# A selective-scan layer on eight cores: small operations of ScalarE and VectorE in other slots of a tile, and a chunk's last placement in two halves

## The chip, the cores and the metric

The kernel runs on the 8 NeuronCores of one Trainium2 chip. Each core runs the same program on its own four sequences of x, with no exchange between cores. The metric is the device time of the slowest core, in microseconds.

## The reference, cut to what matters

x has shape (32, 512, 256). The layer adds a selective scan (256 channels, 64 states each) and then a small feed-forward network:

```python
def ssm(x, ln_w, ln_b, w_xproj, w_dt, b_dt, A_log, Dp, w_out):      # x is layer-normed already
    xn = layernorm(x) * ln_w + ln_b
    proj = xn @ w_xproj                                             # dtr (64), B (64), C (64)
    delta = softplus(dtr @ w_dt + b_dt)
    A = -exp(A_log)                                                 # (256, 64)
    def step(h, (dt, bt, xt, ct)):
        h = exp(dt[..., None] * A) * h + (dt * xt)[..., None] * bt[:, None, :]
        return h, einsum('bdn,bn->bd', h, ct)
    y = scan(step, 0, (delta, B, xn, C))
    return (y + x * Dp) @ w_out

def ffn(x, Win, bin_, W1, b1, W2, b2, Wout, bout):
    s = x @ Win + bin_                                              # (tokens, 64)
    h = relu(s[..., None] * W1 + b1)                                # (tokens, 64, 16)
    return (einsum('btmh,mh->btm', h, W2) + b2) @ Wout + bout

x = x + ssm(layernorm(x), ...)
x = x + ffn(layernorm(x), ...)
```

## The kernel before, in words

**Tiles, chunks, units.** A core has 2048 tokens, cut into 16 tiles of 128 tokens and each tile into two chunks of 64. The state of a chunk is a tensor of 128 partitions (64 states times 2 halves of the channels) by 128 channels by 65 columns, in two buffers (`state[:, k]`); column 0 takes what the chunk before left. A chunk is scanned in 8 units of 16 channels each, so a tile has 16 units, which the code counts as slots 0 to 15 (`UNITS * k + s`).

**One unit.** TensorE multiplies delta (as three bf16 parts) by A into PSUM (`exponent`, L572), ScalarE takes exp of it into one of four buffers (`decay`, L783), and VectorE runs the recurrence over 16 channels and 64 steps in one instruction (L973, "scan"). For the *next* chunk TensorE fills 8 time steps of B times (delta x) into PSUM at a time (`scan_input`, L591) and ScalarE places them into the other state buffer (`place_input`, L770). So a scan of a new chunk needs all eight placements of that chunk. `y_sum` (L630) multiplies the chunk before by C, in eight pieces.

**The order of the work is written out by hand.** Each engine runs the same loop over tiles and slots and waits for semaphores. The small operations hang in slots by the table of numbers at the top (L79 to L95): at `slot` an engine does them after its own work of that unit. The loop of tile `r` prepares tile `r + 3` (`LEAD`; normalise, transpose, project), works on the softplus and delta of tile `r + 2` (`OLD`), scans tile `r`, and finishes tiles `r - 1` and `r - 2` (output projection, feed-forward). In loops 13 to 15 the parts of `LEAD` fall away, in 14 and 15 those of `OLD` too; the feed-forward part begins with loop 2.

**What the change touches, in the order of a tile:**

- `stats_of_x` (VectorE, L1055): part 0 is bn_stats (L1059), part 1 bn_aggr and a sum (L1062, L1064), part 2 a reciprocal and a scale (L1068, L1070), each part in its slot of `STATS_X`. POOL's `root_of_x` uses them late in the tile.
- `DELTA_FIRST`: ScalarE's cast of delta to bf16 (L849). POOL then makes the rest (`rest_of_delta`: L380, L383, L385).
- `SCALE_X`: ScalarE scales the transposed x into xn (L862, twice) and xd = x Dp (L866, twice). TensorE's projection needs xn only; `turn_y` of chunk 1 (L617, slot 10) waits for all four.
- The placement of a chunk's last unit: ScalarE does it in slots 0 and 8; scan 0 or 8 waits for it.
- `DX_REST`: VectorE's subtraction dx minus its bf16 part (L1024) out of `proj_ps`. TensorE's projection (slot 13) waits for it, since it writes the same PSUM; POOL's `rest_of_dx` (L391, L393) uses it.
- `B_REST`: VectorE's subtraction of b minus its bf16 part (L1047). It waits for ScalarE's cast of b (L875), which stands in ScalarE's slot 13 behind dtr (L870) and C (L872), which wait for TensorE's projection (L685, L687) in its slot 13.

**Others that the text names.** `copy_y` (VectorE, L989) stands before the scan of slots 0 and 8; TensorE's first `y_sum` of the chunk, in its slot 1 or 9, waits for it. `y_out` (VectorE, L1104, slot 11) waits for TensorE's L748 and for POOL's x1 + bias (L1207). POOL's order in a tile is: the root and normalisation of x1 (L1176, L350), `softplus_sum` (L366 to L373), carry (L1131, after scans 0 to 3), `rest_of_delta`, carry (after 4 to 7), L1207, `rest_of_dx`, carry, `root_of_x` (L1161, L1165), carry. Scan 8 needs the first of these carries, scan 12 the second. SP issues the loads and stores; its order is not changed.

```python
                        before, kb, sb = slot_before(st, k, s)
                        if is_chunk(2 * before.r + kb + 1) and not first_chunk(before, kb):
                            place_input(before, kb, sb, input_ps)
...
                if slot == (B_REST if r >= 0 else PROJECT):
                    dve.wait_ge(*st.of(b_cast, LEAD, 1))
```

Of the kernel before, what the change touches and what calls it, by code (L numbers as in the profile page):

```python
# [23 lines left out]
ACT = mybir.ActivationFunctionType  # L24
# [26 lines left out]
def build(nc, x, per_row, x_proj, dt_proj, out_proj, bout, out, NS, M, INNER):  # L51
# [26 lines left out]

    FIRST_STATS_X, STATS_X, NORM_X, TURN_X, SCALE_X = 0, (5, 6, 7), 2, 7, 8  # L79
    REST_U = 1  # L80
    PROJECT, B_REST, B_MIDDLE, B_LAST, SUM_DT, TAKE_T = 13, 13, 15, 15, 15, 15

    EXP_T, SUM_U, LN_U, RECIP_U, TURN_DX_FIRST, TURN_DX = 0, 1, 2, 3, 4, 9
    DX_REST, DELTA_FIRST = 9, 8
    FIRST_INPUTS = (15,15,15,15,15,15,15,15)

    Y_TURN, PLACE_C = 2, 4
    MIX, ADD_X = (13, 14), (13, 14, 15)

# [3 lines left out]

    TURN_X1, COPY_X1, SUM_S, HIDDEN = 4, 4, 5, (5, 6, 7, 8)
    SUM_G, BIAS_G, SUM_F, ADD_X1 = (9, 10), 10, 12, 11  # L95
    assert H2 * NS == P and RANK + NS == P and H2 * M == P and UC * TC == 1024

    ctx = ExitStack()
    with ctx:
# [105 lines left out]
        input_filled = sig("input_filled", 16)  # L205
        input_placed = sig("input_placed", 16)
        first_placed = [sig(f"first_placed{p}", 0) for p in range(2)]
        scanned = sig("scanned", 16)
# [348 lines left out]
        def _(pe):  # L557
# [3 lines left out]
            def exponent(st, k, s):  # L561

                pe.wait_ge(*st.of(decay_made, 0, 8 * k + s - (1 if last_chunk(st, k) and s > 0 else 0)))
                if last_chunk(st, k) and s == 1:
                    pe.wait_ge(*st.of(input_placed, 0, UNITS))
                if st.r == 0 and k == 0 and s == 0:
# [9 lines left out]
            def scan_input(st, k, s):  # L576
# [3 lines left out]
                if first_chunk(st, k):  # L580
                    if s >= 2:
                        pe.wait_ge(first_placed[s % 2].handle, s // 2)
                else:
                    if 2 * st.r + k == 0 and s == 0:
                        pe.wait_ge(first_placed[1].handle, UNITS // 2)
                    pe.wait_ge(*st.of(input_placed, 0, 8 * k + s))
                if s == 0:
                    pe.wait_ge(*st.of(rows_loaded[kn], k))
# [164 lines left out]
        def _(act):  # L753
# [10 lines left out]
            def place_input(st, k, s, filled):  # L764
# [3 lines left out]
                if s == UNITS - 1 and not first_chunk(st, k):  # L768
                    act.wait_ge(*st.of(carried, 0, 2 * k + 2))
                act.activation(state[:, (k + 1) % 2, :, 1 + 2 * G * s:1 + 2 * G * (s + 1)],  # L770
                               filled[:, :].rearrange("p (t d) -> p d t", t=2 * G),
                               ACT.Copy)\
                   .then_inc(first_placed[0].handle if first_chunk(st, k) else input_placed.handle, 1)

# [63 lines left out]
            def prepare(st, slot):  # L838
# [16 lines left out]
                if not is_tile(st.r + LEAD):  # L855
                    return
                if slot == SCALE_X:
                    act.wait_ge(*st.of(x_turned, LEAD))
                    act.wait_ge(*st.of(softplus_steps, LEAD - 2))
                    act.wait_ge(*st.of(z_made, -1, 0))  # L860
                    for h in range(H2):
                        act.activation(xn_t[:, (st.r + LEAD) % 2, h, :], tr_ps[:, (2 + h) * P:(3 + h) * P],  # L862
                                       ACT.Identity, bias=by_half[:, 1, h:h + 1], scale=by_half[:, 0, h:h + 1])\
                           .then_inc(x_scaled.handle, 1)
                    for h in range(H2):
                        act.activation(xd_t[:, (st.r + LEAD) % RING, h, :], tr_ps[:, h * P:(h + 1) * P],  # L866
# [42 lines left out]
        def _(dve):  # L909
# [45 lines left out]
            def step(st):  # L955
                r = st.r
                for k in range(2):
                    for s in range(UNITS):
# [3 lines left out]
                        if is_chunk(2 * r + k):  # L962
# [3 lines left out]
                            if s == 0:  # L966
                                for placed in first_placed if 2 * r + k == 0 else ():
                                    dve.wait_ge(placed.handle, UNITS // 2)
                                dve.wait_ge(*st.of(input_placed, 0, 8 * k))
                            if s % 4 == 0:  # L970
                                dve.wait_ge(*st.of(carried, 0, 2 * k + 1 + s // 4))
# [307 lines left out]
```

## Time and profile before

| | us |
|---|---|
| median of 3 runs | 758.75 (757.39 to 758.78) |
| the profiled execution, its own time | 757.1 |
| its span, slowest core (4) | 755.3 |
| spans of the eight cores | 750.2 to 755.3 |
| VectorE busy | 695.3 (92%) |
| TensorE busy | 657.1 (87%) |
| ScalarE busy | 653.9 (87%) |
| POOL busy | 562.8 (75%) |
| the 256 scans | 615.9, mean 2.431 |

The busy times are shares of the whole span. The first scan starts at 49.92 us, the last ends at 735.24, and 18 us of output work follow. The records of two instructions that follow each other directly on VectorE or ScalarE overlap by some 0.08 us, so the time that one costs is read from start to start. Times in the text are from the start of the span.

### The profile page before, as it was taken

Reading aid. Unit: us, or ns where it says so; the run is one execution under the profiler, and the core shown is the slowest. Engines: PE = TensorE matmul, PEld = TensorE weight load, DVE = VectorE, ACT = ScalarE, POOL = GpSimd, SP = SyncE. Lnnn points to the kernel's source line nnn. Section 1 sums busy time; section 2 is a strip of 40 time slices with the busy share of each in tenths; the row PEclk is TensorE's granted clock in tenths of the full one; section 3 lists DMA queues with packets and bytes.
Section 4 is the critical chain, followed back from the end, with each engine's and each line's share of the span. In section 5 each row is a group of like instructions: output and inputs, shape, how many; then the busy total and the mean of one; then the engine's idle time right before and its main releaser. Section 6 shows DMA issues by size and latency. Waiting matters only on the chain.

```text
span 755.3 us, 16971 instructions; the slowest of 8 cores (750.2 to 755.3 us)
## 1 busy us (share of the span) xinstructions
PE 657.1 (87%) x6560; PEld 344.3 (46%) x6560; DVE 695.3 (92%) x599; ACT 653.9 (87%) x990; POOL 562.8 (75%) x310
## 2 busy tenths in 40 slices
PE   2456989899898999999899989989898999899896
PEld 2313435454454545444454545445454544444365
DVE  7369999999999999999999999999999999989991
ACT  3468998999999999998989999998999999798933
POOL 8729879797988889797988979798897959601110
PEclk9997999999999999999999999999999999999999
DMA  3522222222222222222222122222221222121000
GB/s 90 116 73 74 53 72 57 58 68 59 78 51 78 60 64 62 66 71 50 78 61 69 56 67 69 54 81 56 71 64 52 67 57 75 39 72 39 25 16 15
DMA packets 72510, 46.95 MB, mean 62 GB/s; under 512 B 56421, under 2 KB 63014, under 8 KB 72358
## 3 DMA queue, kind: packets, MB, share of 16 engines
q1 hardware_dynamic: 70634, 44.03, 21.3%
q10 hardware_dynamic: 1348, 1.25, 0.6%
q8 instruction: 52, 0.85, 0.5%
q0 software_dynamic: 448, 0.59, 0.4%
q14 instruction: 28, 0.23, 0.1%
HBM read 34.11 MB, written 11.73 MB: 61 GB/s over the span
## 4 chain that ended last, share of the span: by engine, by line
DVE 42%; issue 18%; POOL 16%; PE 10%; ACT 10%; DMA 2%; ACTq 1%; DVEq 0%; POOLq 0%
DVE state L973 35%; POOL sp_t L380 4%; POOL delta_parts_sb L385 4%; ACT decay L783 4%; PE y_ps L630 4%; POOL delta_parts_sb L383 4%; POOL state L1131 3%; ACT hidden L903 2%; PE input_ps L591 2%; PE exponent_ps L572 2%; ACT state L770 1%; DMA dx_rows<-dx_parts 1%; POOL dx_rows L1155 1%; DVE sp_c L359 1%; DMA dx_parts<-dx_parts_sb 1%
## 5 line engine op out<-in xcount | busy, mean ns | idle before, releaser
L973 DVE TENSOR_TENSOR_SCAN state<-decay,state 128x1040 f32<-128x1040 f32 x256 | 615.9, 2431 | 10.9 <-ACT decay L783 7.5
L770 ACT ACTIVATE state<-input_ps 128x1024 f32<-128x1024 f32 x248 | 277.3, 1118 | 43.7 <-PE input_ps L591 39.9
L630 PE MATMUL y_ps<-state,c_cols 128*32 128x128 f32 x3968 | 280.8, 411 | 26.4 <-DVE y_tok L989 23.3
L783 ACT ACTIVATE decay<-exponent_ps 128x1024 f32<-128x1024 f32 x252 | 262.2, 1040 | 4.9 <-PE exponent_ps L572 4.3
L572 PE MATMUL exponent_ps<-delta_rows,a_rows 128*128 128x256 bf16 x1008 | 154.6, 276 | 33.6 <-ACT decay L783 32.1
L630 PEld LDWEIGHTS y_ps<-state,c_cols 128*32 128x32 f32 x3968 | 124.3, 119 | 111.5 <-issue 79.8
L591 PE MATMUL input_ps<-dx_rows,b_rows 128*128 128x512 bf16 x504 | 155.0, 390 | 2.0 <-ACT state L770 1.5
L1131 POOL COPY state<-state 128x64 f32<-128x64 f32 x56 | 96.0, 1715 | 74.9 <-DVE state L973 74.9
L572 PEld LDWEIGHTS exponent_ps<-delta_rows,a_rows 128*128 128x128 bf16 x1008 | 87.0, 98 | 108.5 <-ACT decay L783 85.1
L591 PEld LDWEIGHTS input_ps<-dx_rows,b_rows 128*128 128x128 bf16 x504 | 29.2, 98 | 111.9 <-issue 83.5
L350 POOL TENSOR_SCALAR x_ln<-x,moments,rstd 128x256 f32<-128x256 f32 x14 | 67.4, 4813 | 1.5
L366 POOL TENSOR_TENSOR sp_c<-sp_c,sp_r 128x256 f32<-128x256 f32 x14 | 34.5, 2466 | 38.0 <-ACT sp_r L817 38.0
L903 ACT ACTIVATE hidden<-post_ps,hidden_bias,per_row_sb 128x128 f32<-128x128 f32 x120 | 50.1, 496 | 5.2 <-PE post_ps L731 4.8
L393 POOL TENSOR_TENSOR dx_parts_sb<-dx_tok,dx_parts_sb 128x256 bf16<-128x256 f32 x15 | 39.3, 2622 | 1.2
L385 POOL TENSOR_TENSOR delta_parts_sb<-sp_t,delta_parts_sb 128x256 bf16<-128x256 f32 x15 | 38.5, 2567 | 1.2
L380 POOL TENSOR_TENSOR sp_t<-sp_t,delta_parts_sb 128x256 f32<-128x256 f32 x15 | 34.8, 2323 | 4.1 <-ACT delta_parts_sb L849 4.1
L371 POOL TENSOR_TENSOR sp_t<-sp_t,sp_c 128x256 f32<-128x256 f32 x14 | 36.9, 2637 | 1.1
L373 POOL TENSOR_TENSOR sp_e<-sp_t,xn_t 128x256 f32<-128x256 f32 x14 | 36.8, 2628 | 1.1
L368 POOL TENSOR_TENSOR sp_c<-sp_ln,sp_c 128x256 f32<-128x256 f32 x14 | 36.8, 2628 | 1.1
L1161 POOL TENSOR_TENSOR rstd<-rstd,minus_half 128x2 f32<-128x2 f32 x16 | 21.3, 1334 | 18.3 <-DVE rstd L1070 18.3
L1165 POOL TENSOR_SCALAR root_diag<-ident,rstd 128x128 f32<-128x128 f32 x16 | 33.3, 2082 | 1.6
L383 POOL CAST delta_parts_sb<-sp_t 128x256 bf16<-128x256 f32 x15 | 32.2, 2146 | 1.0
(129 smaller groups left out, 571.3 us busy)
## 6 DMA issues: line engine op xcount, KB each, us to landing
b_rows<-b_parts SPq DMA_DIRECT2D x128, 72.0 KB
delta_rows<-delta_parts SPq DMA_DIRECT2D x256, 36.0 KB
dx_rows<-dx_parts SPq DMA_DIRECT2D x124, 72.0 KB
b_parts<-b_parts_sb SPq DMA_DIRECT2D x64, 48.0 KB, 1.9
delta_parts<-delta_parts_sb SPq DMA_DIRECT2D x32, 96.0 KB, 2.2
dx_parts<-dx_parts_sb SPq DMA_DIRECT2D x60, 48.0 KB, 2.0
x_in<-in_x SPq DMA_DIRECT2D x16, 128.0 KB, 2.3
x_res<-in_x SPq DMA_DIRECT2D x16, 128.0 KB, 2.2
```

The source lines that it names most:

```text
L350: eng.tensor_scalar(dst[:, :], src[:, :], moments[:, n, 0:1], rstd[:, n, 1:2], ALU.subtract, ALU.mult).then_inc(signal.handle, 1)
L380: eng.tensor_tensor(sp_t[:, :, :], sp_t[:, :, :], delta_parts[:, 0, :, :], ALU.subtract)\
L383: eng.tensor_copy(delta_parts[:, 1, :, :], sp_t[:, :, :]).then_inc(delta_rest.handle, 1)
L385: eng.tensor_tensor(delta_parts[:, 2, :, :], sp_t[:, :, :], delta_parts[:, 1, :, :], ALU.subtract)\
L572: last = mm(exponent_of(st, k, s)[:, (q % 4) * G * TC:(q % 4 + 1) * G * TC], a_rows[:, q, :], delta_rows[:, s // 4, :, q % (QD // 2), :], ...
L591: last = mm(filled[:, n * 512:(n + 1) * 512], b_rows[:, kn, q, :], dx_rows[:, kn, :, q, :], start=True, stop=True)
L630: last = mm(y_ps[32 * g:32 * g + 32, 0:P], c_cols[:, kp, t, :], state[:, kp, :, 1 + G * (2 * s + n) + g], start=(s == 0 and n == 0), stop= ...
L770: act.activation(state[:, (k + 1) % 2, :, 1 + 2 * G * s:1 + 2 * G * (s + 1)], filled[:, :].rearrange("p (t d) -> p d t", t=2 * G), ACT.Copy)\
L783: act.activation(decay[:, s % 4, :, 1:W], exponent_of(st, k, s)[:, :].rearrange("p (d t) -> p d t", t=TC), ACT.Exp).then_inc(decay_made.ha ...
L903: act.activation(hidden[:, n, :], post[:, 0:P], ACT.Relu, bias=hidden_bias[:, n:n + 1], scale=by_pair[:, 0, n:n + 1]).then_inc(hidden_made ...
L973: dve.tensor_tensor_scan(stretch, decay[:, s % 4, :, :].rearrange("p d t -> p (d t)"), stretch, 0.0, ALU.mult, ALU.add).then_inc(scanned.h ...
L1131: pool.tensor_copy(dst, state[:, k, ch, W - 1]).then_inc(carried.handle, 1)
```

## The change

Seven numbers of the table move, one placement is cut in two, and a semaphore of its own counts the second half.

```diff
-    FIRST_STATS_X, STATS_X, NORM_X, TURN_X, SCALE_X = 0, (5, 6, 7), 2, 7, 8
+    FIRST_STATS_X, STATS_X, NORM_X, TURN_X, SCALE_XN, SCALE_XD = 0, (6,6,8), 2, 7, 8, 9
...
-    PROJECT, B_REST, B_MIDDLE, B_LAST, SUM_DT, TAKE_T = 13, 13, 15, 15, 15, 15
+    PROJECT, B_REST, B_MIDDLE, B_LAST, SUM_DT, TAKE_T = 13, 12, 15, 15, 15, 15
...
-    DX_REST, DELTA_FIRST = 9, 8
+    DX_REST, DELTA_FIRST = 11, 7
...
+        rest_placed = sig("rest_placed", 2)
...
                 pe.wait_ge(*st.of(decay_made, 0, 8 * k + s - (1 if last_chunk(st, k) and s > 0 else 0)))
                 if last_chunk(st, k) and s == 1:
-                    pe.wait_ge(*st.of(input_placed, 0, UNITS))
+                    pe.wait_ge(*st.of(rest_placed, 0, 1))
...
                     pe.wait_ge(*st.of(input_placed, 0, 8 * k + s))
+                    if s == 0:
+                        pe.wait_ge(*st.of(rest_placed, 0, k))
...
-                act.activation(state[:, (k + 1) % 2, :, 1 + 2 * G * s:1 + 2 * G * (s + 1)],
-                               filled[:, :].rearrange("p (t d) -> p d t", t=2 * G),
-                               ACT.Copy)\
-                   .then_inc(first_placed[0].handle if first_chunk(st, k) else input_placed.handle, 1)
+                placed = first_placed[0] if first_chunk(st, k) else input_placed
+                parts = 2 if s == UNITS - 1 else 1
+                for part in range(parts):
+                    ch = slice(part * (P // parts), (part + 1) * (P // parts))
+                    act.activation(state[:, (k + 1) % 2, ch, 1 + 2 * G * s:1 + 2 * G * (s + 1)],
+                                   filled[:, :].rearrange("p (t d) -> p d t", t=2 * G)[:, ch, :],
+                                   ACT.Copy).then_inc((rest_placed if part else placed).handle, 1)
...
-                if slot == SCALE_X:
+                if slot == SCALE_XN:
                     act.wait_ge(*st.of(x_turned, LEAD))
                     act.wait_ge(*st.of(softplus_steps, LEAD - 2))
-                    act.wait_ge(*st.of(z_made, -1, 0))
...
+                if slot == SCALE_XD:
+                    act.wait_ge(*st.of(z_made, -1, 0))
...
                                 dve.wait_ge(*st.of(input_placed, 0, 8 * k))
+                            if s == UNITS // 2:
+                                dve.wait_ge(*st.of(rest_placed, 0, k))
```

The statistics of x stand in slots 6 (parts 0 and 1) and 8 (part 2) in place of 5, 6 and 7. Scans 0 to 3 of a chunk (the first 64 channels) wait for the first half of the last placement, scans 4 to 7 for the second too.

VectorE's order in a tile of the middle, from the scans of slots 3 to 5 up to the x1 sum of slot 13, before (the scan is the row `state<-decay,state`):

```order
L973 SCALAR_TENSOR_TENSOR state<-decay,state 128x1040 x2
L1059 BN_STATS stats<-x_in 128x6
L973 SCALAR_TENSOR_TENSOR state<-decay,state 128x1040
L1062 BN_AGGR moments<-stats 128x2
L1064 TENSOR_SCALAR rstd<-moments 128x1
L973 SCALAR_TENSOR_TENSOR state<-decay,state 128x1040
L1068 RECIPROCAL x_rec<-rstd 128x1
L1070 TENSOR_SCALAR rstd<-x_rec,moments 128x1
L989 COPY y_tok<-y_ps 128x128
L973 SCALAR_TENSOR_TENSOR state<-decay,state 128x1040 x2
L1024 TENSOR_TENSOR dx_tok<-proj_ps,dx_parts_sb 128x256
```

and on from there:

```order
L973 SCALAR_TENSOR_TENSOR state<-decay,state 128x1040 x2
L1004 TENSOR_TENSOR z_t<-tr_ps,xd_t 128x2x64
L1104 TENSOR_TENSOR y_out<-post_ps,x 128x256
L973 SCALAR_TENSOR_TENSOR state<-decay,state 128x1040 x2
L1047 TENSOR_TENSOR b_tok<-proj_ps,b_parts_sb 128x64
L1078 TENSOR_TENSOR x<-post_ps,x_res 128x256
```

The same stretch in the changed kernel (its lines are 9 further down):

```order
L982 SCALAR_TENSOR_TENSOR state<-decay,state 128x1040 x3
L1068 BN_STATS stats<-x_in 128x6
L1071 BN_AGGR moments<-stats 128x2
L1073 TENSOR_SCALAR rstd<-moments 128x1
L982 SCALAR_TENSOR_TENSOR state<-decay,state 128x1040
L998 COPY y_tok<-y_ps 128x128
L982 SCALAR_TENSOR_TENSOR state<-decay,state 128x1040
L1077 RECIPROCAL x_rec<-rstd 128x1
L1079 TENSOR_SCALAR rstd<-x_rec,moments 128x1
```

```order
L982 SCALAR_TENSOR_TENSOR state<-decay,state 128x1040 x3
L1013 TENSOR_TENSOR z_t<-tr_ps,xd_t 128x2x64
L1033 TENSOR_TENSOR dx_tok<-proj_ps,dx_parts_sb 128x256
L1113 TENSOR_TENSOR y_out<-post_ps,x 128x256
L982 SCALAR_TENSOR_TENSOR state<-decay,state 128x1040
L1056 TENSOR_TENSOR b_tok<-proj_ps,b_parts_sb 128x64
L982 SCALAR_TENSOR_TENSOR state<-decay,state 128x1040
L1087 TENSOR_TENSOR x<-post_ps,x_res 128x256
```

copy_y now follows scan 7 directly, dx's rest has gone behind scan 11 and in front of y_out, and b's rest stands between scans 12 and 13.

ScalarE's slots 7 to 10 of such a tile, before:

```order
L783 ACTIVATE decay<-exponent_ps 128x16x64
L770 ACTIVATE state<-input_ps 128x128x8
L903 ACTIVATE hidden<-post_ps,hidden_bias,per_row_sb 128x128 x2
L783 ACTIVATE decay<-exponent_ps 128x16x64
L770 ACTIVATE state<-input_ps 128x128x8
L849 ACTIVATE delta_parts_sb<-sp_t 128x256
L862 ACTIVATE xn_t<-tr_ps,per_row_sb 128x128 x2
L866 ACTIVATE xd_t<-tr_ps,per_row_sb 128x128 x2
L903 ACTIVATE hidden<-post_ps,hidden_bias,per_row_sb 128x128 x2
L783 ACTIVATE decay<-exponent_ps 128x16x64
L770 ACTIVATE state<-input_ps 128x128x8
L853 ACTIVATE dx_parts_sb<-proj_ps 128x2x128
```

and in the changed kernel:

```order
L789 ACTIVATE decay<-exponent_ps 128x16x64
L777 ACTIVATE state<-input_ps 128x128x8
L855 ACTIVATE delta_parts_sb<-sp_t 128x256
L910 ACTIVATE hidden<-post_ps,hidden_bias,per_row_sb 128x128 x2
L789 ACTIVATE decay<-exponent_ps 128x16x64
L777 ACTIVATE state<-input_ps 128x64x8 x2
L867 ACTIVATE xn_t<-tr_ps,per_row_sb 128x128 x2
L910 ACTIVATE hidden<-post_ps,hidden_bias,per_row_sb 128x128 x2
L789 ACTIVATE decay<-exponent_ps 128x16x64
L777 ACTIVATE state<-input_ps 128x128x8
L859 ACTIVATE dx_parts_sb<-proj_ps 128x2x128
L873 ACTIVATE xd_t<-tr_ps,per_row_sb 128x128 x2
```

delta's cast stands a slot earlier, xd a slot later behind dx's cast, and the placement of slot 8 is two instructions.

## Rows read from the trace of the kernel before

**Rows 1.** The chain that ended last: its shares by engine.
```profile
DVE 42%; issue 18%; POOL 16%; PE 10%; ACT 10%; DMA 2%; ACTq 1%; DVEq 0%; POOLq 0%
```
**Rows 2.** Waits of VectorE, 100 to 690 us: who for whom, total, times, longest.
```profile
DVE y_out L1104 <- issue: 7.6, 11, 0.7
DVE state L973 <- ACT decay L783: 6.4, 14, 0.7
```
**Rows 3.** Timeline of VectorE in tile 8: start, length, instruction, [idle before <-releaser].
```profile
412.78 0.15 DVE L1062 BATCH_NORM_AGGREGATE moments<-stats 128x2 f32<-128x6 f32 x1
...
413.03 2.53 DVE L973 TENSOR_TENSOR_SCAN state<-decay,state 128x1040 f32<-128x1040 f32 x1
...
415.78 0.28 DVE L989 COPY y_tok<-y_ps 128x128 f32<-128x128 f32 x1
...
418.74 2.32 DVE L973 TENSOR_TENSOR_SCAN state<-decay,state 128x1040 f32<-128x1040 f32 x1 [0.45 <-ACT decay L783]
420.99 0.40 DVE L1024 TENSOR_TENSOR dx_tok<-proj_ps,dx_parts_sb 128x256 f32<-128x256 f32 x1
...
427.47 4.96 DVE L973 TENSOR_TENSOR_SCAN state<-decay,state 128x1040 f32<-128x1040 f32 x2
432.36 0.19 DVE L1047 TENSOR_TENSOR b_tok<-proj_ps,b_parts_sb 128x64 f32<-128x64 f32 x1
...
432.80 2.31 DVE L973 TENSOR_TENSOR_SCAN state<-decay,state 128x1040 f32<-128x1040 f32 x1
```
**Rows 4.** Timeline of POOL in tile 8.
```profile
410.75 2.63 POOL L373 TENSOR_TENSOR sp_e<-sp_t,xn_t 128x256 f32<-128x256 f32 x1
...
415.97 2.79 POOL L380 TENSOR_TENSOR sp_t<-sp_t,delta_parts_sb 128x256 f32<-128x256 f32 x1 [0.31 <-ACT delta_parts_sb L849]
...
426.32 0.72 POOL L1207 TENSOR_TENSOR x<-x,bout_sb 128x256 f32<-128x256 f32 x1
...
427.46 2.79 POOL L393 TENSOR_TENSOR dx_parts_sb<-dx_tok,dx_parts_sb 128x256 bf16<-128x256 f32 x1
```
**Rows 5.** Timeline of ScalarE in tile 8.
```profile
415.46 0.43 ACT L849 ACTIVATE delta_parts_sb<-sp_t 128x256 bf16<-128x256 f32 x1
...
416.44 0.66 ACT L866 ACTIVATE xd_t<-tr_ps,per_row_sb 128x128 f32<-128x128 f32 x2
...
417.62 1.09 ACT L783 ACTIVATE decay<-exponent_ps 128x1024 f32<-128x1024 f32 x1
...
430.20 0.28 ACT L875 ACTIVATE b_parts_sb<-proj_ps 128x128 bf16<-128x128 f32 x1
```
**Rows 6.** Timeline of TensorE in tile 8.
```profile
416.16 1.12 PE L630 MATMUL y_ps<-state,c_cols 128*32 128x128 f32 x16 [0.88 <-DVE y_tok L989]
...
417.96 0.66 PE L742 MATMUL post_ps<-hidden,w_diag 128*64 128x128 f32 x8
418.77 0.61 PE L572 MATMUL exponent_ps<-delta_rows,a_rows 128*128 128x256 bf16 x4
...
428.61 0.56 PE L687 MATMUL proj_ps<-x_proj_sb,xn_t 128*128 128x64 f32 x4
```
**Rows 7.** Timeline of VectorE in tile 0, statistics back to back.
```profile
52.17 0.40 DVE L1059 BATCH_NORM_STATS2 stats<-x_in 128x6 f32<-128x256 f32 x1
...
52.82 0.15 DVE L1064 TENSOR_SCALAR rstd<-moments 128x1 f32<-128x1 f32 x1
```
**Rows 8.** Timelines of ScalarE, TensorE and VectorE in tile 1.
```profile
116.58 1.03 ACT L783 ACTIVATE decay<-exponent_ps 128x1024 f32<-128x1024 f32 x1
...
126.29 0.28 ACT L875 ACTIVATE b_parts_sb<-proj_ps 128x128 bf16<-128x128 f32 x1
...
117.67 0.61 PE L572 MATMUL exponent_ps<-delta_rows,a_rows 128*128 128x256 bf16 x4
...
123.35 4.97 DVE L973 TENSOR_TENSOR_SCAN state<-decay,state 128x1040 f32<-128x1040 f32 x2
```
**Rows 9.** Timeline of VectorE in tile 15.
```profile
715.81 2.32 DVE L973 TENSOR_TENSOR_SCAN state<-decay,state 128x1040 f32<-128x1040 f32 x1 [1.13 <-issue]
```

More of the change, by code:

```diff
@@ L76, in build @@
     C_RING = 4
-    FIRST_STATS_X, STATS_X, NORM_X, TURN_X, SCALE_X = 0, (5, 6, 7), 2, 7, 8
+    FIRST_STATS_X, STATS_X, NORM_X, TURN_X, SCALE_XN, SCALE_XD = 0, (6,6,8), 2, 7, 8, 9
     REST_U = 1
-    PROJECT, B_REST, B_MIDDLE, B_LAST, SUM_DT, TAKE_T = 13, 13, 15, 15, 15, 15
+    PROJECT, B_REST, B_MIDDLE, B_LAST, SUM_DT, TAKE_T = 13, 12, 15, 15, 15, 15
     EXP_T, SUM_U, LN_U, RECIP_U, TURN_DX_FIRST, TURN_DX = 0, 1, 2, 3, 4, 9
-    DX_REST, DELTA_FIRST = 9, 8
+    DX_REST, DELTA_FIRST = 11, 7
     FIRST_INPUTS = (15,15,15,15,15,15,15,15)
     Y_TURN, PLACE_C = 2, 4
-    MIX, ADD_X = (13, 14), (13, 14, 15)
+    MIX, ADD_X = (13,14), (13,14,15)
     LAST_Y_PARTS, LAST_Y_SUM = 2, (8, 11)
     LAST_Y, LAST_MIX, LAST_TILE = 4, 6, {7: (0, 1), 8: (2, 3), 10: (4, 5)}
-    TURN_X1, COPY_X1, SUM_S, HIDDEN = 4, 4, 5, (5, 6, 7, 8)
-    SUM_G, BIAS_G, SUM_F, ADD_X1 = (9, 10), 10, 12, 11
+    TURN_X1, COPY_X1, SUM_S, HIDDEN = 4, 4, 5, (5,6,7,8)
+    SUM_G, BIAS_G, SUM_F, ADD_X1 = (9,10), 10, 12, 11
     assert H2 * NS == P and RANK + NS == P and H2 * M == P and UC * TC == 1024
```

## The prediction

> **What bounds the kernel.** I read the chain of waits first: most of it lies on VectorE, and POOL holds 16% though POOL computes nothing that the scans read at once [rows 1]. Then VectorE's waits in the steady part: 7.6 us in 11 waits before y_out and 6.4 us in 14 waits of a scan for its decay, so about 0.69 and 0.46 us a tile [rows 2]. There is little else to gain there. Then one tile of the middle, on four engines, in order of time [rows 3 to 6]. Each tile from 2 to 11 has the same pattern. I count units 0 to 15 of a tile as in the code: copy_y at 415.78 stands before scan 8.
>
> Three things are to be seen there.
> 1. ScalarE and TensorE lead VectorE by about a us only. TensorE stops at unit 9 until VectorE has copied y (idle 0.88, [rows 6]); from exponent(10) at 418.77 on it shows no idle time in the timeline up to the projection's end at 429.17 (428.61 + 0.56). ScalarE then casts b from 430.20 to 430.48 [rows 5].
> 2. A POOL operation that is issued while a scan runs ends some 0.5 us after that scan does, and the next scan takes that much longer. The op issued at 410.75 ends at 413.38, and the scan at 413.03, issued meanwhile, takes 2.53 instead of 2.31; the pair from 427.47 takes 4.96 with the POOL op of 427.46 to 430.25 between them (two clean scans, whose records overlap by 0.08, take 4.54) [rows 3, 4]. So a gap between scans costs the larger of VectorE's own small work and about 0.42 us (of POOL's pending op, counted from 0.08 before the scan's end).
> 3. y_out, the operation just before the scan of 427.47 [rows 3], waits for POOL's bias of x1, which ends at 427.04 [rows 4].
>
> **The change, part by part** (steady tile, against the times of the rows).
>
> *Statistics.* Before, bn_stats after scan 5 (0.40 long [rows 7], 0.32 to the next start) lay beside a POOL op that cost the gap its 0.48 anyway, so removing it gives nothing. The second part, 0.25 us from 412.78 to 413.03 [rows 3], lay in the gap after scan 6, beside a POOL op too: scan 7 in effect began at 413.25 (413.03 + 2.53 - 2.31). Now both stand there: three operations that depend on one another. In the start they took 52.17 to 52.82, and 0.07 more until the next instruction [rows 7]: 0.72 us. Scan 7 begins at 412.78 + 0.72 = 413.50, **0.25 us later**. The third part (0.30 us: scan 7 is over at 413.03 + 2.53 - 0.08 = 415.48, copy_y starts at 415.78 [rows 3]) leaves the place ahead of copy_y: **0.30 earlier**. Together copy_y moves by 0.05 earlier, or up to 0.08 later if POOL's next op, the carry, now comes in ahead of scan 7. I take 0. The third part now lies after scan 8, where POOL's pending op costs 0.42 anyhow.
>
> *ScalarE.* delta's first part (0.30 start to start) goes from unit 8 to 7, xd (0.50 for its two, 416.44 to 416.94) from 8 to 9. decay(9), at 417.62 before [rows 5], loses 0.80 ahead of it and keeps the 0.30 of unit 7. The halved placement adds a start: a 1024-wide decay takes 1.09 us, delta's 256-wide cast 0.43 [rows 5], so 0.86 ns an element and 0.21 fixed, of which 0.13 overlaps with the next (0.43 long, 0.30 from start to start): **+0.1 us**, with 0 and 0.2 as its bounds. decay(9) so starts 0.4 us earlier, at 417.2, and is done at 418.3. The wait of 0.45 before scan 9 [rows 3] **goes**.
>
> *What that is worth.* The row shows VectorE idle 0.45 us before scan 9; but POOL's op of 415.97, held during scan 8, ran in this very gap and ended at 418.76 [rows 4]. With the gap closed it runs in front of scan 9 all the same. Scan 9 starts some 0.1 us earlier, not 0.45. The Trainium skill, page "SBUF — State Buffer", section "Who interferes with whom", has the rule that speaks against the change here: VectorE, with two inputs from SBUF, and GpSimd exclude each other for a whole instruction. By the waits alone both idle times of a tile would come back, 1.1 us in 11 tiles, 12 us in all; by the rule nearly none of the 0.45. The trace is on the rule's side, with its scans of 2.53 against 2.31.
>
> *dx's rest*, 0.40 us long and 0.31 to the next start [rows 3], goes from unit 9 to 11. Before it lay beside a POOL cast (0.3). After scan 11 it lies in y_out's wait. **0**, and y_out comes 0.2 to 0.4 us earlier: POOL's chain to the bias (three ops on delta, the carry) starts with delta's cast, for which the op of 415.97 had waited 0.31 [rows 4], and which now comes a unit sooner. TensorE's projection at unit 13 now waits for dx's rest: done at about 426.8, wanted at 428.0; covered by 1.2 us. POOL's own two ops on dx start when it is done, at 426.8 against 426.99.
>
> *b's rest.* It goes from unit 13 to 12, and is read only after ScalarE's cast of b (unit 13 of ScalarE, behind TensorE's projection). That cast ends at 430.48 [rows 5]; scan 12 of 427.47 is over at 429.79. So VectorE **waits**, with scans 13 to 15 behind it and nobody else's work to fill in. How early can the cast be? TensorE's y sum is tied to copy_y (unmoved). After it TensorE works through to 417.96 + 0.66 = 418.62 [rows 6], where exponent(10) had waited until 418.77. So 0.15 to 0.22 us is all it can gain; I take 0.18: cast done 430.30, b's rest 430.33, scan 13 at 430.44, the next instruction 2.24 later, x1's sum 0.33 (0.44 less b's rest of 0.11): scan 14 at 433.01, against 432.80 before [rows 3]. **+0.2 us in each of tiles 2 to 11, +2.0.** Bounds: -0.1 if the cast comes 0.5 earlier, +0.7 if xd delays TensorE there too.
>
> *Tiles 0 and 1* have no feed-forward work on TensorE. There exponent(11) at 117.67 starts right as decay(10), issued at 116.58, is done [rows 8]. xd's 0.5 now stands before decay(10): TensorE and the cast of b (126.57) slip by 0.5, to 127.07. Scan 12 of 123.35 was over at 125.66 [rows 8]. Scan 13 begins at 127.21, scan 14 at 129.78; before it was 123.35 + 4.97 - 0.08 + 0.44 = 128.68 (0.44 from 432.36 to 432.80, b's rest and x1's sum [rows 3]). **+1.1 each, +2.2.** Bounds +0.6 and +1.6.
>
> *Tile 12* has no statistics; its scans reach unit 12 sooner and the cast does not: +0.2 as the others and as much again, +0.4. *Tiles 13 to 15* have no b. In 14 and 15 scan 8 waits 1.1 us for the last placement [rows 9]; half of that placement is 0.55 less. But the decays behind it lead by little, so I count 0.2 in tile 15, 0 in 14, and 0.3 in 13, where y_out comes earlier: -0.5.
>
> The start: ScalarE's xd now stands behind dx's cast, but the first placement waits for a DMA. 0.
>
> Sum: 2.0 + 2.2 + 0.4 - 0.5 = **+4.1 us**. The profiled execution took 757.1; the three runs are 757.39, 758.75 and 758.78, so the four average 758.0. Forecast 758.0 + 4.1 = **762.1 us**. A change within 0.2% (1.5 us) can't be told from none.
>
> **The rivals.**
> - *The cast of b is in time, and it is faster.* The point from which this decides is 429.9 for the cast's end: scan 12 then ends at about 429.5, POOL's pending op costs 0.42 in any case, and b's rest hides under it. Scan 14 begins at 432.5, 0.3 earlier than before; ten tiles give -3.0, and with tiles 13 to 15 -3.5: 754.5 us. For it: y_out's and decay's waits do go, and ScalarE is 0.4 earlier at unit 9. Against it: TensorE has no idle time left between 418.77 and the projection.
> - *Both idle times come back whole*: -12, 746 us. The 2.53 and the 4.96 speak against it.
> - *Nothing to be measured*: the wait for b is 0.2 shorter and tiles 0 and 1 lose half of what I count: within 1.5 us of 758.
> - *xd delays TensorE in every tile*, as in tiles 0 and 1: turn_y (unit 10) waits for xd and exponent(11) for decay(10). +0.7 in ten tiles and the rest as above: 767 us. Against it: TensorE has eight small matmuls of w2 there, of 0.66, that cover it.
>
> **How the numbers follow.** Forecast (slower by 2 to 7 us) 0.47; faster through b 0.21; both idle times back 0.04; nothing measurable 0.16; xd in every tile 0.12. So faster by over 0.2%: 0.25; within: 0.16; slower: 0.59. The range leaves out the 746 and most of the 767: 754.5 to 766.5. The likeliest case alone: 760 to 765.
>
> **What would show it.** Right: VectorE idle 0.6 to 0.9 us before b's rest in tiles 2 to 11 and over 1 us in tiles 0 and 1, released by ScalarE's cast; no idle before scan 9 but a longer scan 9 or 8; y_out's wait under 0.3; two placements of 0.6 in place of the last. Wrong: b's rest without a wait, copy_y after scan 7 over 0.2 us from where it was, or tiles 0 and 1 no longer than before.

## The result, and the profile after

The changed kernel takes 761.81 us (median of 14 runs, 759.7 to 763.67) against 758.76 us of the kernel before (14 runs, 756.85 to 760.84): a ratio of 1.0044, 95% interval 1.0032 to 1.0055, so slower by 3.3 us by that ratio (2.4 to 4.2; the medians differ by 3.05). All these runs are in the same state of the chip. Forecast: 762.1.

The profiled execution took 759.7 us, its slowest core (core 6) 757.9; of before it was core 4 with 755.3. First the chain that ended last:
```profile
DVE 47%; PE 22%; issue 15%; ACT 10%; POOL 4%; DMA 2%; ACTq 1%; DVEq 0%; POOLq 0%
```
POOL's 16% [rows 1] have shrunk to 4%. Then VectorE's waits from 100 to 690 us (who for whom, total, times, longest):
```profile
DVE b_tok L1056 <- ACT b_parts_sb L882: 13.5, 12, 1.4
DVE state L982 <- ACT decay L789: 1.1, 3, 0.7
DVE y_out L1113 <- PE post_ps L751: 0.5, 1, 0.5
```
The two waits that stood here before (7.6 and 6.4 us, [rows 2]) are gone but for 1.6 us, and one of 13.5 us has come. Were waits the measure, the kernel would be the same; it is slower, and the tile says where. VectorE in tile 8, core 6 (start, length, instruction, idle time before it):
```profile
416.98 0.40 DVE L1068 BATCH_NORM_STATS2 stats<-x_in 128x6 f32<-128x256 f32 x1
...
417.70 2.31 DVE L982 TENSOR_TENSOR_SCAN state<-decay,state 128x1040 f32<-128x1040 f32 x1
419.93 0.26 DVE L998 COPY y_tok<-y_ps 128x128 f32<-128x128 f32 x1
420.12 2.54 DVE L982 TENSOR_TENSOR_SCAN state<-decay,state 128x1040 f32<-128x1040 f32 x1
...
422.88 7.23 DVE L982 TENSOR_TENSOR_SCAN state<-decay,state 128x1040 f32<-128x1040 f32 x3
...
430.72 0.42 DVE L1113 TENSOR_TENSOR y_out<-post_ps,x 128x256 f32<-128x256 f32 x1
431.06 2.31 DVE L982 TENSOR_TENSOR_SCAN state<-decay,state 128x1040 f32<-128x1040 f32 x1
434.46 0.22 DVE L1056 TENSOR_TENSOR b_tok<-proj_ps,b_parts_sb 128x64 f32<-128x64 f32 x1 [1.08 <-ACT b_parts_sb L882]
434.60 2.31 DVE L982 TENSOR_TENSOR_SCAN state<-decay,state 128x1040 f32<-128x1040 f32 x1
...
437.14 2.31 DVE L982 TENSOR_TENSOR_SCAN state<-decay,state 128x1040 f32<-128x1040 f32 x1
```
The same tile on ScalarE: decay(9), xd, and the cast of b:
```profile
418.96 1.21 ACT L777 ACTIVATE state<-input_ps 128x512 f32<-128x512 f32 x2
...
421.32 1.15 ACT L789 ACTIVATE decay<-exponent_ps 128x1024 f32<-128x1024 f32 x1
...
423.45 0.77 ACT L873 ACTIVATE xd_t<-tr_ps,per_row_sb 128x128 f32<-128x128 f32 x2
...
434.14 0.28 ACT L882 ACTIVATE b_parts_sb<-proj_ps 128x128 bf16<-128x128 f32 x1
```
And on POOL:
```profile
417.53 0.30 POOL L1140 COPY state<-state 128x64 f32<-128x64 f32 x1
417.78 2.70 POOL L381 TENSOR_TENSOR sp_t<-sp_t,delta_parts_sb 128x256 f32<-128x256 f32 x1
...
427.89 2.74 POOL L1216 TENSOR_TENSOR x<-x,bout_sb 128x256 f32<-128x256 f32 x1
```
Count from copy_y, which is at 415.78 before and at 419.93 now. Scan 9 comes 2.96 after it before [rows 3] and 2.95 now, although its wait of 0.45 is gone: scan 8 is 0.23 longer, and the third part of the statistics, moved into this gap, takes the rest. Scan 12 comes 11.69 after it before and 11.13 now: 0.56 earlier. y_out's wait is gone, which before was 0.69:
```profile
427.13 0.42 DVE L1104 TENSOR_TENSOR y_out<-post_ps,x 128x256 f32<-128x256 f32 x1 [0.69 <-issue]
```
The cast of b starts 14.42 after it before [rows 5] and 14.21 now, 0.21 earlier. It ends at 434.42, scan 12 at 433.37, so 1.08 us are idle, and scan 14 comes 17.21 after copy_y where it was 17.02 [rows 3]: 0.19 later.

By stages, from the starts of each tile's scan 0 in the timelines (us a tile; the mean of tiles 2 to 11):

| kernel, core | 0 | 1 | 2 to 11 | 12 | 13 | 14 | 15 |
|---|---|---|---|---|---|---|---|
| before, 4 (slowest) | 42.60 | 41.65 | 43.44 | 43.36 | 42.49 | 41.10 | 39.69 |
| before, 3 | 42.73 | 42.73 | 43.14 | 43.15 | 42.55 | 40.26 | 39.69 |
| changed, 6 (slowest) | 43.83 | 43.20 | 43.57 | 43.42 | 41.93 | 40.23 | 39.49 |

From core 4 to core 6: +1.2, +1.6, +1.3 in ten tiles, +0.1, -0.6, -0.9, -0.2, and 0.2 in the start and the tail: +2.6, the difference of the spans.

The table also shows what I had not looked at: the kernel before does not run alike on its cores. Seven cores take 43.13 to 43.31 us in tiles 2 to 11, and the slowest 43.44. (One of the seven, core 5, takes 43.4 in five of the tiles and 43.1 to 43.3 in the others.) In the changed kernel all eight take 43.54 to 43.59. Around scan 8 of tile 8, core 3 of before, on POOL:
```profile
412.20 0.67 POOL L380 TENSOR_TENSOR sp_t<-sp_t,delta_parts_sb 128x256 f32<-128x256 f32 x1
412.93 2.30 POOL L383 CAST delta_parts_sb<-sp_t 128x256 bf16<-128x256 f32 x1
```
and on VectorE:
```profile
412.42 5.00 DVE L973 TENSOR_TENSOR_SCAN state<-decay,state 128x1040 f32<-128x1040 f32 x2
...
422.94 0.43 DVE L1104 TENSOR_TENSOR y_out<-post_ps,x 128x256 f32<-128x256 f32 x1 [0.43 <-PE post_ps L748]
```
There POOL's operation starts 0.22 us ahead of scan 8 and takes 0.67. On core 4 it starts at 415.97 [rows 4], 0.01 ahead of scan 8, and takes 2.79. With POOL one operation ahead, scan 9 follows without a wait, y_out waits 0.43, and the tile is 0.3 us shorter. The other tiles and cores agree: wherever in tiles 2 to 11 the operation starts 0.13 to 0.25 us ahead of scan 8 it takes 0.67 to 0.70, and wherever it starts between 0.02 ahead and 0.04 behind it takes 2.75 to 2.80 (on core 5 once 0.06 ahead, and 0.69).

### The profile page after: what moved, and what is told of

Same layout as the page of the kernel before. It is cut to its first block, busy times and chain, and to the rows that moved or that the text cites. A ratio compares the mean times of both kernels' runs of the same rounds, so it can differ in the third digit from the quotient of the medians.

```text
span 757.9 us, 17003 instructions; the slowest of 8 cores (755.5 to 757.9 us)
## 1 busy us (share of the span) xinstructions
PE 659.4 (87%) x6560; PEld 345.5 (46%) x6560; DVE 695.4 (92%) x599; ACT 654.1 (86%) x1021; POOL 529.1 (70%) x310
## 4 chain that ended last, share of the span: by engine, by line
DVE 47%; PE 22%; issue 15%; ACT 10%; POOL 4%; DMA 2%; ACTq 1%; DVEq 0%; POOLq 0%
DVE state L982 40%; PE y_ps L633 9%; PE input_ps L594 5%; ACT decay L789 4%; PE exponent_ps L573 3%; PE post_ps L745 2%; ACT state L777 1%; ACT c_cols L840 1%; ACT hidden L910 1%; DMA dx_rows<-dx_parts 1%; POOL dx_rows L1164 1%; DVE sp_c L360 1%; DVE x_ln L1049 1%; DVE stats L1091 1%; DMA dx_parts<-dx_parts_sb 1%
## 5 line engine op out<-in xcount | busy, mean ns | idle before, releaser
L777 ACT ACTIVATE state<-input_ps 128x1024 f32<-128x1024 f32 (+1 forms) x279 | 280.5, 1023 | 46.7 <-PE input_ps L594 44.5
L1140 POOL COPY state<-state 128x64 f32<-128x64 f32 x56 | 51.3, 916 | 101.2 <-DVE state L982 101.2
L367 POOL TENSOR_TENSOR sp_c<-sp_c,sp_r 128x256 f32<-128x256 f32 x14 | 33.7, 2406 | 38.5 <-ACT sp_r L823 38.5
L1174 POOL TENSOR_SCALAR root_diag<-ident,rstd 128x128 f32<-128x128 f32 x16 | 36.1, 2258 | 1.6
L1216 POOL TENSOR_TENSOR x<-x,bout_sb 128x256 f32<-128x256 f32 x15 | 35.1, 2341 | 0.5 <-DVE x_ln L351 0.5
L394 POOL TENSOR_TENSOR dx_parts_sb<-dx_tok,dx_parts_sb 128x256 bf16<-128x256 f32 x15 | 34.1, 2276 | 1.2
```

The costliest lines, as they stand in the source:

```text
L777: act.activation(state[:, (k + 1) % 2, ch, 1 + 2 * G * s:1 + 2 * G * (s + 1)], filled[:, :].rearrange("p (t d) -> p d t", t=2 * G)[:, ch, ...
L1140: pool.tensor_copy(dst, state[:, k, ch, W - 1]).then_inc(carried.handle, 1)
```

## The experiments

Each ratio is to the kernel before, run beside it. "Version 1" is the kernel of experiment 1, the changed kernel with b's rest in slot 13. Each kernel was profiled once. "Steady" is the mean of tiles 2 to 11, worked out from each trace; where it isn't said otherwise all eight cores lie within 0.05 us of it. Times "after copy_y" that name no tile are means of the same ten tiles.

**1. The changed kernel with b's rest back in slot 13.**
```diff
-    PROJECT, B_REST, ... = 13, 12, ...
+    PROJECT, B_REST, ... = 13, 13, ...
```


> The changed kernel with b's rest back in slot 13. Theory (VectorE's wait for ScalarE's cast of b is the loss): the 1.08 us wait before b's rest goes, POOL's pending op costs 0.42 in that gap all the same, and b's rest costs its 0.11 behind scan 13 instead of 0.14 behind scan 12. A tile of the middle falls from 43.56 us to about 42.8 to 43.0, tiles 0 and 1 by 0.9 each: some 8 us less than the changed kernel, so about 5 us below the kernel before. Rival (the wait for b only fills time that VectorE would spend waiting for TensorE or ScalarE a slot later): the idle time reappears before y_out, x1's sum or a decay, the tile stays above 43.4, and the time is within 2 us of the changed kernel.

752.6 us, ratio 0.9924 with its 95% interval [0.9902, 0.9947]: faster than both kernels. Steady 42.87, tiles 0 and 1 at 42.8 and 42.2, tile 12 at 42.7; tiles 13 to 15 as in the changed kernel. So, with the rest of the change in place, the new slot of b's rest costs 9.2 us, 0.7 in each steady tile. All of VectorE's waits from 100 to 690 us:
```profile
DVE state L982 <- ACT decay L789: 0.9, 2, 0.7
DVE x L1087 <- PE post_ps L718: 0.6, 2, 0.3
DVE y_out L1113 <- PE post_ps L751: 0.5, 1, 0.5
DVE state L982 <- ACT state L777: 0.2, 1, 0.2
```
The end of tile 8 on VectorE:
```profile
426.65 4.96 DVE L982 TENSOR_TENSOR_SCAN state<-decay,state 128x1040 f32<-128x1040 f32 x2
431.53 0.19 DVE L1056 TENSOR_TENSOR b_tok<-proj_ps,b_parts_sb 128x64 f32<-128x64 f32 x1
431.69 0.43 DVE L1087 TENSOR_TENSOR x<-post_ps,x_res 128x256 f32<-128x256 f32 x1
432.03 2.31 DVE L982 TENSOR_TENSOR_SCAN state<-decay,state 128x1040 f32<-128x1040 f32 x1
```
Scan 13 is not 1.08 us earlier for nothing: the pair takes 4.96 with POOL's dx operation (426.75, 2.68 long) beside it, where the changed kernel had a clean 2.31 on each side of the wait. Scan 12 to scan 14 takes 5.38 here and 6.08 there, so of the 1.08 only 0.7 comes back. POOL need not be what takes the rest, for x1's sum also waits for TensorE's output projection:
```profile
431.06 0.59 PE L718 MATMUL post_ps<-out_proj_sb,z_t 128*128 128x256 f32 x2
```
It ends at 431.65 and x1's sum starts at 431.69, so scan 14 could hardly have come sooner with POOL idle. The two bounds lie within 0.05 us of each other here; experiment 5 tells them apart.

**2. The kernel before with nothing but b's rest in slot 12.** The same edit on the kernel before.

> The kernel before with only b's rest moved from slot 13 to 12. Theory: VectorE waits for the cast of b, as in the changed kernel, and nothing else of the change is there to lengthen or shorten it: +0.3 to +0.5 us a tile in tiles 0 to 12, so +4 to +6 us over the kernel before. Rival (the loss comes from xd behind decay(9) and from the three statistics in one gap): under 0.1 us a tile, no more than 1 us in all.

766.11 us, 1.0097 [1.0069, 1.0126]; steady 43.85 to 43.98. VectorE's longest waits from 100 to 690 us, on core 7:
```profile
DVE b_tok L1047 <- ACT b_parts_sb L875: 10.8, 12, 2.0
DVE y_out L1104 <- issue: 6.9, 10, 0.7
DVE state L973 <- ACT decay L783: 6.3, 12, 0.8
```
The two old waits stay beside the new one. The move costs 7.3 us here, more than the 4 to 6 I gave it; no core is left in the shorter pattern.

**3. The changed kernel with xd back in slot 8.**
```diff
-    ..., SCALE_XN, SCALE_XD = ..., 8, 9
+    ..., SCALE_XN, SCALE_XD = ..., 8, 8
```


> The changed kernel with xd back in slot 8 behind xn. Theory: xd in slot 9 delays the cast of b only where TensorE has no feed-forward work, so tiles 0 and 1 get 0.3 to 0.5 us each back; in the tiles of the middle xd again stands before decay(9), exponent(10) starts 0.3 later, the cast of b with it, and each of ten tiles is 0.2 to 0.4 us longer: +2 us in all. Rival (xd in slot 9 delays TensorE in every tile): every tile 0.2 to 0.5 us shorter, -3 to -6 us.

766.8 us, 1.0119 [1.0098, 1.014], 5 us above the changed kernel; steady 43.90 to 44.07. In the steady tiles it is as expected, only larger: the cast of b starts 14.6 to 14.7 us after copy_y and not 14.2, and the tile is 0.3 to 0.5 longer. In tile 0 the cast of b starts 0.9 us sooner on core 6 (35.4 us after scan 0 and not 36.3) and the tile is 43.08; but other cores take 42.9 to 43.9. In tile 1 of core 6, decay(10) is issued 0.8 us sooner and the cast of b comes at the same place, 34.8 us after scan 0: ScalarE waits 0.93 us for TensorE's scan inputs instead, and TensorE's y sum stands ahead of those. So it is on six cores; on cores 3 and 4 the cast comes at 33.7 and the tile takes 42.4. What I had said of xd holds in tile 0 on some cores, and in tile 1 on two at most.

**4. The kernel before with xd alone in slot 9.**

> The kernel before with only xd moved from slot 8 to 9. Theory (a gap before a scan that a POOL op fills is worth nothing): the wait of scan 9 for its decay goes on the core that had it, the tile becomes 0 to 0.3 us shorter there and stays at 43.15 us on the cores that had no such wait; tiles 0 and 1 do not get longer, since nobody waits for the cast of b in slot 13. -2 to 0 us. Rival (the idle time of rows 2 is worth what it says): -0.45 us a tile on a core with that wait, and -5 us in all.

757.28 us, 0.9992 [0.9979, 1.0004]: no difference that shows. Yet steady is 43.12 to 43.15 on every core; the pattern of 43.44 is on none. With nothing else moved into the gap, scan 9 comes 2.76 to 2.80 after copy_y and has no wait; on core 4 of before it was 2.98.

**5. Version 1 with the statistics in slots 5, 6, 7.**

> The changed kernel with b's rest in slot 13 (as in e1_b13) and the statistics back in slots 5, 6 and 7. Theory (a gap costs the larger of VectorE's small work and POOL's pending op): the gap after scan 6 becomes 0.25 us shorter, copy_y moves 0.30 later, the gap after scan 8 keeps its 0.3 to 0.42 through POOL's op. A tile of 42.86 us becomes 42.9 to 43.0, so +0.5 to +1.5 us over e1_b13, and POOL's op after the carry again comes close to scan 8. Rival (only the sum of VectorE's work counts): no change, within 0.03 us a tile.

753.12 us, 0.9945 [0.9929, 0.996]; steady 42.93, 0.07 more than version 1, which is what copy_y moves (20.95 after scan 0 here, 20.89 there). Behind copy_y this order is the faster one on VectorE: scan 9 comes 2.60 after it and not 2.95, scan 12 10.92 and not 11.13. Nothing of that is left at scan 14, which comes 16.54 after it, in version 1 16.52. The list of waits has a line of 2.9 us that version 1 has with 0.6:
```profile
DVE x L1087 <- PE post_ps L718: 2.9, 12, 0.5
```
and in tile 8:
```profile
431.54 0.42 DVE L1087 TENSOR_TENSOR x<-post_ps,x_res 128x256 f32<-128x256 f32 x1 [0.20 <-PE post_ps L718]
```
x1's sum waits for TensorE's output projection, which ends 16.16 after copy_y, in version 1 16.14. The rival of experiment 1 had named such a wait, but as one that takes nearly the whole gain; it takes only what VectorE gains beyond it.

**6. Version 1 with the last placement in one piece** (`place_input`, and the three waits for `rest_placed`, as before).

> As e1_b13, with the last placement of a chunk in one piece. Theory: in the tiles of the middle its end comes 0.1 us after the wish of scan 8 at most, 0 to 0.1 us a tile; tiles 13 to 15, where scan 8 waits for the placement, lose the 1.0 us or so that they have gained: +1 to +2 us over e1_b13 in all. Rival (the halves cost ScalarE 0.1 us a chunk and give nothing): 0.05 to 0.1 us less a tile, and tiles 13 to 15 unchanged, -1 us.

756.41 us, 0.9983 [0.997, 0.9996]; steady 43.06, 0.20 more, against 0 to 0.1 expected. Tiles 0 and 1 lose some 0.6 and 0.7 on the average of the cores, which I had not expected; tiles 13 to 15 lose 0.1, 0 and 0.2, not 1.0 together. The place is scan 0, not scan 8. VectorE at the start of tile 9:
```profile
440.68 0.29 DVE L994 COPY y_tok<-y_ps 128x128 f32<-128x128 f32 x1
441.09 4.56 DVE L978 TENSOR_TENSOR_SCAN state<-decay,state 128x1040 f32<-128x1040 f32 x2
```
ScalarE at the same time:
```profile
439.92 1.08 ACT L775 ACTIVATE state<-input_ps 128x1024 f32<-128x1024 f32 x1
```
Scan 0 starts 0.41 after copy_y where it takes 0.2 elsewhere (scan 8 above: 419.93 to 420.12): it waits for the placement, which ends at 441.00. The list of waits hides this, since the idle time is 0.12 us.

**7. Version 1 with dx's rest in slot 9.**

> As e1_b13, with dx's rest back in slot 9. Theory: there it lies beside POOL's op that holds the gap for 0.42 us anyway, in slot 11 it lies in the time that y_out waits for POOL: both are free, within 0.1 us a tile of 42.86 us, within 1.5 us of e1_b13. Rival (0.31 us of VectorE's work are on the path in one of the two places): 0.2 to 0.3 us a tile one way or the other, 2 to 3 us.

751.7 us, 0.9924 [0.9908, 0.994]; steady 42.85. The same, with y_out waiting 5.6 us in 13 waits: a wait that costs nothing, since it stands where dx's rest stood; scan 12 comes 11.13 after copy_y in both.

**8. Version 1 with delta's first part in slot 8.**

> As e1_b13, with delta's cast back in slot 8. Theory: POOL's op on delta misses the gap between scans 7 and 8, its chain up to the bias of x1 comes a unit later, VectorE waits 0.3 to 0.7 us for it before y_out, as core 4 did before the change: +0.3 to +0.6 us a tile, +3 to +7 us over e1_b13. Rival (the chain has slack, as ScalarE is the one that is late): no wait before y_out, within 1 us.

756.37 us, 0.998 [0.9967, 0.9992]; steady 43.12, 0.25 more, and y_out's wait (4.1 us) and decay's (2.4 us) are partly back. TensorE's output projection ends where it did, 16.15 after copy_y; VectorE comes to x1's sum only at 16.4 to 16.5.

**9. Version 1 with xd in slot 8.**

> The changed kernel with b's rest in slot 13 and xd back in slot 8: all parts of the change stand but two. It tells what xd in slot 9 is worth once b's rest has no wait. My prediction held that xd ahead of decay(10) delays tiles 0 and 1 by 0.5 us each: then tiles 0 and 1 are 0.3 to 0.5 us shorter than the 42.8 and 42.2 of the kernel with b's rest in 13 and xd in 9, and the tiles from 2 to 11 stay at 42.87. Theory now: xd in 8 only puts decay(9) 0.5 us later, ahead of scan 9, so tiles 2 to 11 are 0.1 to 0.3 us longer (43.0 to 43.15), tiles 0 and 1 no shorter, and the time is 2 to 4 us above 752.6. Rival: with the copy of b off the path nothing waits, and it is the same within 1 us.

756.61 us, 0.9981 [0.9968, 0.9994]; steady 43.33, 0.46 more (0.1 to 0.3 expected); tiles 0 and 1 at 42.8 and 42.2, unchanged. VectorE's waits from 100 to 690 us come to 2.2 us, exactly what version 1 has, and still ten tiles are 4.6 us longer. VectorE in tile 8:
```profile
421.16 7.75 DVE L982 TENSOR_TENSOR_SCAN state<-decay,state 128x1040 f32<-128x1040 f32 x3
...
429.68 5.03 DVE L982 TENSOR_TENSOR_SCAN state<-decay,state 128x1040 f32<-128x1040 f32 x2
```
POOL there:
```profile
421.08 0.67 POOL L386 TENSOR_TENSOR delta_parts_sb<-sp_t,delta_parts_sb 128x256 bf16<-128x256 f32 x1
421.69 2.34 POOL L1140 COPY state<-state 128x64 f32<-128x64 f32 x1
423.99 2.74 POOL L1216 TENSOR_TENSOR x<-x,bout_sb 128x256 f32<-128x256 f32 x1
```
Scans 9 to 11 take 7.75 where the changed kernel takes 7.23. POOL's delta operation, which stood beside scan 9 and ended after it, slips into the gap ahead of scan 9 (0.67 long); the carry and the bias of x1 then each meet a scan of their own, one scan earlier than before. A decay a little later makes hardly a wait on VectorE; it changes which POOL operation lands on which scan. POOL isn't all of it: TensorE is later too, its output projection ends 16.44 after copy_y and not 16.14. So 0.3 of the 0.46 would be there whatever POOL does, and x1's sum comes at 16.6, 0.2 behind TensorE.

**10. Version 1 with b's rest in slot 14.**

> The changed kernel with b's rest in slot 14, one later than in the kernel before. The copy's 0.11 us then stands after scan 14 and not after scan 13. If all that counted was that the cast of b should be over, it is as with slot 13: 42.87 us a tile, 752.6 us in all, within 1 us. Rival: b's transposes and copies come after b's rest, and one slot later they are late for the next tile's first units: 0.1 to 0.4 us a tile longer.

755.13 us, 0.9949 [0.9931, 0.9966]; steady 42.99, 0.12 more than version 1. Neither of the two: nothing waits for b. VectorE after scan 14:
```profile
436.16 0.20 DVE L1056 TENSOR_TENSOR b_tok<-proj_ps,b_parts_sb 128x64 f32<-128x64 f32 x1
436.27 0.43 DVE L1091 BATCH_NORM_STATS2 stats<-x 128x6 f32<-128x256 f32 x1
436.60 2.31 DVE L982 TENSOR_TENSOR_SCAN state<-decay,state 128x1040 f32<-128x1040 f32 x1
```
From scan 14 (433.93) to scan 15 it is 2.67 us; without b's rest it is 2.55 (432.03 to 434.58 in version 1). From scan 13 to scan 14 it is the same 3.15 with b's rest and without it. There, x1's sum waits for TensorE:
```profile
432.95 0.59 PE L718 MATMUL post_ps<-out_proj_sb,z_t 128*128 128x256 f32 x2
433.58 0.43 DVE L1087 TENSOR_TENSOR x<-post_ps,x_res 128x256 f32<-128x256 f32 x1
```
The projection ends at 433.54 and scan 13 at 433.50. In slot 13 b's rest hides ahead of this bound; in slot 14 nothing hides it.

**11. The kernel before with delta's first part alone in slot 7.**

> The kernel before with delta's first part in slot 7 alone. In the kernel before one core of the profiled execution takes 43.44 us a tile and the others 43.13 to 43.21, depending on whether a POOL operation starts just before or just after scan 8. Theory: with delta's cast a unit sooner POOL's chain on delta is ahead on every core, so all cores show 43.13 to 43.2 us in tiles 2 to 11, none 43.4, and the time is 0 to 2 us shorter; decay(9) then also comes 0.3 us sooner. Undone in the version with b's rest in 13 this part cost 0.25 us a tile; if that is what it is worth here too, tiles are at 42.9 and the time 2.5 us shorter. Rival: the core with 43.44 is there still, and the time is the same.

757.2 us, 0.9985 [0.9974, 0.9997]; steady 43.11 to 43.17 on all cores, as the theory has it. The 0.25 us that this part is worth in version 1 does not show.

**12. The kernel before with nothing but the placement in halves.**

> The kernel before with only the last placement of a chunk in two halves. If scan 0 waits for the placement here too, as where the halves were undone in the version with b's rest in 13 (0.20 us a tile), tiles 2 to 11 are 0.1 to 0.2 us shorter and the time is 1 to 2 us shorter, of which up to 1 us is in tiles 13 to 15. Rival: ScalarE pays for one more start ahead of decays that VectorE waits for in this kernel (0.46 us a tile), and it is the same or up to 1 us longer.

758.55 us, 1.0009 [0.9997, 1.0021]; steady 43.31 to 43.49. The rival held. In every one of the ten tiles, on every core, POOL's operation on delta starts with scan 8 or up to 0.09 us behind it and takes 2.7 us; so the pattern in which POOL is ahead is on no core, although six of the eight have it before. Most cores have tiles of both 43.2 and 43.5. That the halves put delta's cast, which stands behind them on ScalarE in slot 8, just too late for POOL is my reading and was not tested by itself. Tiles 13 and 15 give 0.1 and 0.2 back.

## Why the prediction was right, and where its steps were not

The time (762.1 against 761.8), the sign and the main cause were right: the new slot of b's rest makes VectorE wait for ScalarE's cast, with scans behind it, and this takes more than the two old waits give back. That the time came within 0.3 us is in part luck: the forecast was a change of 4.1 from a base of 758.0, and what was measured is a change of 3.3 from 758.8, with the terms below off in both directions. By steps:

- **Statistics, copy_y.** copy_y stands 20.87 us after scan 0, before it was 20.92: the -0.05 that was named, and 0.07 us a tile in experiment 5. That the third part costs nothing behind scan 8 was wrong at scan 9 (2.95 after copy_y with it, 2.60 in experiment 5 without); it did not show in the time, since x1's sum waits for TensorE, or in the changed kernel b's rest for its cast.
- **ScalarE's split and decay(9).** From the start of the two halves to the next instruction it is 1.00 us (418.96 to 419.96), for whole placements that other work follows at once 0.96 to 1.01, so of the +0.1 at most 0.04 shows. The wait before scan 9 went, and scan 9 came 0.01 us earlier after copy_y, where 0.1 was forecast; scan 8 now takes 2.54, a longer scan as forecast.
- **The exclusion of VectorE and POOL.** By the Trainium skill, page "SBUF — State Buffer", section "Who interferes with whom", the port pair that VectorE and GpSimd share is an exclusive lock, and a VectorE instruction with two inputs from SBUF contends with a GpSimd instruction that reads SBUF. The trace agrees in the lengths: the same POOL operation takes 0.67 in a gap and 2.7 to 2.8 beside a scan, and scans 9 to 11 of experiment 9 take 7.75 without any wait, 7.23 in the changed kernel. The 0.45 of scan 9 proves less than I made of it, since the statistics were moved into the same gap: with xd alone moved (experiment 4) scan 9 comes 0.2 sooner after copy_y than on core 4 of before, and with the statistics left where they were (experiment 5) 0.38. And version 1's 0.7 of 1.08 is bounded by TensorE as well. No run took POOL's operations away, so the exclusion is read from the rows and not isolated.
- **dx's rest: 0.** Right (experiment 7).
- **b's rest, +0.2 a tile.** Right where it was worked out: the cast 0.21 earlier (0.18 forecast), scan 14 0.19 later. The idle time before it is 1.08 and not 0.6 to 0.9, since y_out and scan 12 came 0.56 earlier and I had counted on 0.2 to 0.4; that changes the wait and not the time, which the cast sets. With copy_y's 0.05 the profiled core is 0.13 us a tile longer: +1.3 in place of +2.0, the term that was sized too large.
- **Tiles 0 and 1, +1.1 each.** The size was near (+1.2 and +1.6 from core 4 to core 6), the reason was not. These two tiles differ by up to 1.2 us between the cores of one run; on the average of all eight the change adds 0.8 and 0.6. b's rest alone makes all of that (0.8 in each, experiment 1 against the changed kernel). xd's delay is seen in tile 0 on some cores, in tile 1 on two of eight, and with b's rest in 13 it costs these tiles nothing (experiment 9).
- **Tile 12, +0.4.** Scan 14 is 0.26 later (37.97 us after scan 0, before 37.71), and 0.2 comes back at the next scan 0, whose placement is halved: +0.06. This return at scan 0 was missing from the working altogether.
- **Tiles 13 to 15, -0.5.** Measured -1.6 from core 4 to core 6. Of this 0.8 is tile 14, which takes 41.1 to 41.3 on five cores of before, core 4 among them, and 40.3 on the other three; in the changed kernel it is 40.2 to 40.5 on all. Against core 3 it is -0.6, 0.0 and -0.2.
- **The base.** The working took core 4 for the kernel. For the time of the slowest core that was fair, but the steady tile of the others was 0.3 us shorter, so for them the change costs 0.4 us a tile and not 0.13. Nor are the parts a sum: in version 1 single parts are worth 0.46 (xd), 0.25 (delta), 0.20 (halves), 0.07 (statistics) and 0 (dx) us a tile, while alone on the kernel before, against its cores at 43.16, xd and delta bring nothing and the halves cost some 0.2.
- **What the working did not have: TensorE's output projection.** It ends 16.12 to 16.18 us after copy_y in version 1 and in experiments 4 to 8, 10 and 11, and 16.15 to 16.21 on six cores of before, and wherever VectorE is there in time, x1's sum starts 0.04 behind it and scan 14 comes 16.5 to 16.6 after copy_y. Those cores of before stand at this bound already, so xd or delta alone can bring them nothing, and version 1 is shorter by the 0.07 of copy_y and the 0.20 that the halves give at scan 0, together the 0.28 from 43.14 to 42.86. Taking a part out of version 1 costs time where VectorE then misses the bound (delta) or the bound itself is later (xd, by 0.30).

The first rival ("the cast in time, 754.5") had the right sign and too small a price: 3.5 us of gain. Experiment 1 meets its condition by another way, with b's rest later and not the cast earlier, and gains 5.6. That b's rest in slot 12 is the loss is shown from both sides (experiments 1 and 2) and by its wait. TensorE's bound is read from the traces of all kernels, with no run made to move it alone; how POOL's operations fall on the scans is argued from rows, and a model that gives the 0.25, or the 0.16 that is left of xd's 0.46, beforehand is still open.

## What to carry to other kernels

A small operation moved one slot earlier on the engine that sets the time must be set against the end of what it reads, on the other engine, in that tile; 1 us of slack missing there costs more than several well-placed moves bring. The lists of waits don't measure time: of a wait of 0.45 us 0.01 came back, since moved work and a longer scan filled it, and 4.6 us came without any more wait. Look for the engine behind the one that you speed up: here TensorE's output projection held scan 14 wherever VectorE came earlier. A small operation is free ahead of such a bound, and costs its full length (0.12) where there is none. And look at all cores before taking the slowest for the kernel.

## What was not expected of the hardware

One program, on one chip, showed two steady patterns on different cores, 43.14 and 43.44 us a tile, by whether a POOL operation started some 0.2 us ahead of a scan or together with it; one core changed over in mid-run (43.31 on average). With 0.3 or 0.5 us of ScalarE's work moved by a slot all eight cores were in the shorter one (experiments 4 and 11, one profiled execution each, where before has six). The same POOL operation takes 0.67 us in a gap and 2.7 to 2.8 us beside a scan.
